# Second attention: the order of its copies, and softmax sums inverted once per head and query instead of once per output value

## The chip, the cores and the metric

The kernel runs on one core of a Trainium2 chip. Its metric is the time of one execution on the device, in microseconds (us), taken as the median of several runs. A core has five engines with their own queues: TensorE (PE in the profile, its weight loads PEld), VectorE (DVE), ScalarE (ACT), GpSimd (POOL) and SyncE (SP, which issues DMAs). Each engine works through its own instructions in order, and the engines wait for each other on semaphores.

## The reference

Two layers on x of 128 sequences x 64 positions x 128 features. Each layer is a cross attention to ctx (also 128x64x128) with 16 heads of 8 features, then a mixture of experts. The first layer has 32 experts of which 4 are chosen; the second has 8 of which 2 are chosen. The part that the change touches is the attention of the second layer:

```
x = x + L0_xattn(layernorm(x), ctx);  x = x + L0_ffn(layernorm(x))
x = x + L1_xattn(layernorm(x), ctx);  x = x + L1_ffn(layernorm(x))
# L1_xattn
Q, K, V = q @ Wq + bq, k @ Wk + bk, v @ Wv + bv          # split into 16 heads of 8
Q = Q * cos + rotate_half(Q) * sin;  K = K * cos + rotate_half(K) * sin
attn = softmax(Q K^T / sqrt(8))                          # over the 64 keys, per head
out = (attn V, heads side by side) @ Wo + bo
```

## The kernel before

The 8192 rows are 64 tiles of 128 rows. An attention works on two tiles (four sequences) per pass, so each layer has 32 passes. `attention(layer)` is built twice; `bodies` unrolls the first and last passes and loops over the rest. In each engine's program a body i holds work of several neighbouring passes: the numbers in `on(k)` say which (pass i+1's projections stand beside pass i's softmax and pass i-1's output). So the stage is a software pipeline whose order is written out by hand, engine by engine, and the rate is set by the slowest cycle of waits through it.

For the second layer (`layer` = 1) a pass goes as follows. A unit r is a group of four heads (32 features), and there are four units.

- TensorE, `body_with_rotation`: `scores(i)` (L939, queries by keys into U_, four banks) needs the spread keys Kbd and that the exponentials of pass i-1 have been read out of U_; `values(pv)` multiplies the probabilities Pt by the values (L1001) and sums them over keys (L1007, weights `den_of`), both into bank O_; then the four `projections` of the next pass (L1027, L1028; P_ plain, M_ for the rotation); `maxima(i)` turns the row maxima (L951); `turned(i)` makes the scores the other way round (L970) and subtracts the maxima (L982); `rows_turned` (L1057) turns the normalised rows of pass i-3, `next_values` (L1035) makes V, `gate` (L1069) the router's logits of pass i-3, `output` (L1044, L1048) is the product with Wo, and `inputs` (L1020, L1022) turns the inputs of pass i+2.
- VectorE, `body_with_sums`: the row maxima of the scores (L605, four instructions); `divide(pv)`: a reciprocal of the 128x256 sums in O_ (L653), then the product with the values (L655); `weigh` and `rotate` (L661 four times, L672) which make the rotated queries and keys of pass i+1, semaphore `rope`; `combine(i.at(3))`, three additions (L579, L581, L584) which add the first mixture's gathered rows to X; `read_logits` (L628); statistics (L547), `add_output` (L677), `choose` (L641, L645), `moments_of_both` (L563 to L570).
- ScalarE, `body_with_spreads`: `inputs_copied` (L852), `place_values` (L792), `expert_rows` (L811), `normalise` (L838), `keep_top` (L776, L777), `maxima_copied` (L847), `rows_copied` (L783: the turned rows of pass i-3 out of M_, which the gate reads), `spread` of the keys (L766, four instructions, waits for `rope`), `exps` (L746, four instructions, wait for `turned`), `spread` of the queries (L766).
- GpSimd, `body_with_gathers`: gather 0 of pass i+4 (L426, two indirect DMAs; it waits for an addition of `combine`), `scale_both` (L444, L447: the reciprocal roots for both layer norms, waits for `offsets`, L570), then gathers 1, 2 and 3 (two indirect DMAs each).

The sum over keys is laid out for all features: each of the 8 features of a head gets a copy of the head's sum, so 128 partitions x 256 queries hold every sum 8 times.

The constant tensor `fixed` is loaded once at the start by one DMA (L202); `den_of` and `ident` are parts of it. The lines around the reciprocal are:

```
nc.vector.reciprocal(rec, O_[:, 2 * D:4 * D])                      # L653
nc.vector.tensor_tensor(aoT[q], O_[:, 0:2 * D], rec, ALU.mult)     # L655
```

## Time and profile before

| what | us |
|---|---|
| median of 3 runs | 1741.23 (1739.35 to 1749.11) |
| the profiled execution's own time | 1742.33 |
| its span in the profile | 1740.5 |
| busy, of the span: PE, DVE, ACT, POOL | 1376.3, 1184.1, 971.2, 1091.5 |
| second attention, 28 passes from 893.51 to 1253.50 | 359.99 |

The profile shows one execution. Busy time is the time in which an engine worked on at least one instruction, over all stages. A pass of the second attention is counted from one start of the scores (L939) to the next.

### The profile page before, as it was taken

Reading aid. Unit: us, or ns where it says so; the run is one execution under the profiler, and the core shown is the slowest. Engines: PE = TensorE matmul, PEld = TensorE weight load, DVE = VectorE, ACT = ScalarE, POOL = GpSimd, SP = SyncE. Lnnn points to the kernel's source line nnn. Section 1 sums busy time; section 2 is a strip of 40 time slices with the busy share of each in tenths; the row PEclk is TensorE's granted clock in tenths of the full one; section 3 lists DMA queues with packets and bytes.
Section 4 is the critical chain, followed back from the end, with each engine's and each line's share of the span. In section 5 each row is a group of like instructions: output and inputs, shape, how many; then the busy total and the mean of one; then the engine's idle time right before and its main releaser. Section 6 shows DMA issues by size and latency. Waiting matters only on the chain. (4 is left out here: it accounts for less than half of the span.)

```text
span 1740.5 us, 56390 instructions
## 1 busy us (share of the span) xinstructions
PE 1376.3 (79%) x19788; PEld 1060.4 (61%) x19791; DVE 1184.1 (68%) x3530; ACT 971.2 (56%) x2450; POOL 1091.5 (63%) x1338
## 2 busy tenths in 40 slices
PE   5999999649577777777278888888844899999784
PEld 3777777414477676766156666666632678877563
DVE  5888888699577777777268888888868222222165
ACT  3788888436355555554167767667735444444332
POOL 3777787400577777774776677677210777777773
PEclk9999999869899999999589989899965899999988
DMA  4211111000244444443242222222000221221174
GB/s 161 95 39 45 45 37 40 19 5 1 53 110 105 108 104 108 110 103 98 59 163 60 60 63 62 55 63 63 27 13 1 54 54 54 54 55 54 54 232 135
DMA packets 136994, 122.84 MB, mean 71 GB/s; under 512 B 27675, under 2 KB 121915, under 8 KB 136123
## 3 DMA queue, kind: packets, MB, share of 16 engines
q0 software_dynamic: 26624, 56.35, 12.8%
q1 hardware_dynamic: 110078, 64.47, 12.4%
q8 instruction: 65, 1.06, 0.2%
q10 hardware_dynamic: 192, 0.67, 0.1%
q14 instruction: 35, 0.29, 0.1%
HBM read 80.24 MB, written 41.18 MB: 70 GB/s over the span
## 5 line engine op out<-in xcount | busy, mean ns | idle before, releaser
L1577 POOL DMA_INDIRECT arena<-expert_rows,token_of_slot x432 | 415.8, 963 | 282.7 <-issue 221.8
L426 POOL DMA_INDIRECT arena<-slot_results,slot x256 | 250.3, 978 | 101.4 <-issue 71.1
L1968 DVE TENSOR_TENSOR arena<-bank,arena 128x352 f32<-128x352 f32 x144 | 75.4, 524 | 223.7 <-ACT arena L1947 223.7
L1901 PE MATMUL bank<-W,arena 128*128 x576 | 200.4, 472 | 0.9 <-ACT arena L1959 0.9
L1812 POOL DMA_INDIRECT token_results<-arena,slot x144 | 141.1, 980 | 54.2 <-issue 45.4
L452 POOL TENSOR_TENSOR arena<-arena,fixed 128x1024 f32<-128x1024 f32 x64 | 122.6, 1917 | 53.9 <-ACT arena L754 51.6
L1675 PE MATMUL bank<-arena 128*128 128x128 f32 x1152 | 144.0, 279 | 0.0
L1915 PEld LDWEIGHTS bank<-W,arena 128*128 128x128 f32 (+1 forms) x864 | 115.9, 193 | 38.5 <-issue 31.3
L746 ACT ACTIVATE arena<-bank 128x512 f32<-128x512 f32 x256 | 131.3, 598 | 11.4 <-PE bank L982 11.4
L1675 PEld LDWEIGHTS bank<-arena 128*128 128x128 f32 x1152 | 137.1, 195 | 0.2
L1620 PE MATMUL bank<-fixed,arena 128*128 128x128 f32 x288 | 48.0, 290 | 102.2 <-DMA arena<-expert_rows,token_of_slot 102.1
L1915 PE MATMUL bank<-W,arena 128*128 (+1 forms) x864 | 121.9, 277 | 1.8 <-ACT arena L1954 1.8
L1901 PEld LDWEIGHTS bank<-W,arena 128*128 128x128 f32 x576 | 101.0, 195 | 33.9 <-issue 4.7
L1947 ACT ACTIVATE arena<-bank 128x352 f32<-128x352 f32 x144 | 66.7, 463 | 96.6 <-PE bank L1901 96.6
L1770 DVE TENSOR_SCALAR arena<-bank,arena 128x128 f32<-128x128 f32 x288 | 99.0, 344 | 31.2 <-PE bank L1675 31.2
L653 DVE RECIPROCAL arena<-bank 128x256 f32<-128x256 f32 x64 | 112.0, 1751 | 9.8 <-PE bank L1007 9.6
L1505 PE MATMUL bank<-arena 128*128 128x288 f16 (+1 forms) x384 | 86.1, 393 | 39.7 <-DVE arena L1444 21.3
L939 PE MATMUL bank<-arena 32*64 32x256 f32 x2048 | 85.1, 441 | 36.5 <-ACT arena L746 34.8
L766 ACT ACTIVATE arena<-arena,fixed 128x256 f32<-128x256 f32 x256 | 108.8, 508 | 4.1 <-DVE arena L672 4.1
L1731 ACT ACTIVATE arena<-bank,fixed 128x512 f32<-128x512 f32 x72 | 49.4, 687 | 106.8 <-PE bank L1620 106.8
L1953 ACT ACTIVATE arena<-bank 128x256 f32<-128x256 f32 x144 | 55.2, 383 | 92.4 <-PE bank L1926 92.4
L1703 PE MATMUL bank<-W,arena 128*128 x576 | 104.8, 304 | 0.0
(231 smaller groups left out, 3442.5 us busy)
## 6 DMA issues: line engine op xcount, KB each, us to landing
slot_results<-arena SPq DMA_DIRECT2D x72, 256.0 KB, 2.4
arena<-in_ctx SPq DMA_DIRECT2D x64, 128.0 KB, 2.2
expert_rows<-arena SPq DMA_DIRECT2D x64, 128.0 KB
arena<-token_results SPq DMA_DIRECT2D x32, 256.0 KB, 3.5
arena<-expert_rows,token_of_slot POOLq DMA_INDIRECT x432, 2.5
W<-in_w SPq DMA_DIRECT2D x4, 1032.0 KB
X<-in_x SPq DMA_DIRECT2D x32, 128.0 KB, 2.2
arena<-slot_results,slot POOLq DMA_INDIRECT x256
```

Of the source, the lines that this page charges most:

```text
L426: nc.gpsimd.indirect_dma_start(out=gb[i.par][:, to:to + D], out_offset=None, in_=ys, in_offset=bass.IndirectOffsetOnAxis(ap=slot[:, at, k: ...
L452: nc.gpsimd.tensor_tensor(dst[i.par].rearrange("p (b j k) -> p b j k", b=4, j=4), src[i.par].rearrange("p (b k) -> p b k", b=4).unsqueeze( ...
L653: nc.vector.reciprocal(rec, O_[:, 2 * D:4 * D]).then_inc(s["o_recip"], 1)
L746: nc.scalar.activation(Pt[r], U_[r][:, :], ACT.Exp, scale=SCALE).then_inc(s["probs"], 1)
L766: last = nc.scalar.activation(dst[i.par].rearrange("p (b j k) -> p b j k", b=4, j=4)[:, :, j, :], src[i.par].rearrange("p (b k) -> p b k", ...
L1577: nc.gpsimd.indirect_dma_start(out=XE[n % R][:, c * ROW:(c + 1) * ROW], out_offset=None, in_=ts, in_offset=bass.IndirectOffsetOnAxis(ap=to ...
L1675: last = nc.tensor.matmul(H_[2 * i.par + half][:, at:at + P], Wc[i.par][:, c * W1_0 + u * F0:c * W1_0 + (u + 1) * F0], XT[i.par][:, c * P: ...
L1703: last = nc.tensor.matmul(y, HA[pv.par][:, c * P:(c + 1) * P], W0b[:, bass.ds(x_e, 1), :], start=False, stop=True, skip_group_check=True)
L1770: nc.vector.tensor_scalar(GL[i.par][:, at], h[:, c, 0, :], Wc[i.par][:, b:b + 1], LIMIT, ALU.add, ALU.min)
L1812: nc.gpsimd.indirect_dma_start(out=yt[half], out_offset=bass.IndirectOffsetOnAxis(ap=row_of_slot[:, at:at + 1], axis=0), in_=YE[n % 4][:, ...
L1901: last = nc.tensor.matmul(H_[2 * r + u][:, 0:F1], XT[i.par][:, c * P:(c + 1) * P], W1a[:, bass.ds(x_e, 1), u * F1:(u + 1) * F1], start=Tru ...
L1915: last = nc.tensor.matmul(Y_[j.par][:, d * P:(d + 1) * P], AT[d % 2][0:f, k * P:(k + 1) * P], W1b[0:f, bass.ds(x_e, 1), k * P:(k + 1) * P] ...
```

## The change

It has three parts, all in the second attention but for the constants.

Sums. TensorE no longer sums the probabilities for 128x256 outputs. With the weights `den_at` it makes 32 products of 128x32 weights and 64 columns, all accumulated into 128x64 of O_ (row 32r + 4*sq + head holds the sum of unit r, sequence sq). VectorE inverts this 128x64 block (`invert_sums`). ScalarE copies the 128x256 values out of O_ into the new tile `sums` (`values_copied`). TensorE then spreads the 128x64 reciprocals over 128x256 of O_ by four products with the weights `den_to` (`scales_spread`), and VectorE multiplies the copied values by them (`scale_values`, after the rotation). Two semaphores are new, `o_copied` and `o_scales`.

Orders. ScalarE: the spread of the keys stands ahead of `rows_copied`. VectorE: `read_logits` stands inside `combine`, ahead of its last addition. GpSimd: gather 1 stands ahead of `scale_both`. TensorE: `scales_spread(pv)` stands between `maxima(i)` and `turned(i)`. ScalarE: `values_copied(pv)` stands ahead of `maxima_copied(i)`.

Constants. `fixed` gets 256 + 512 more columns of float32 (`den_at`, `den_to`), from 917 to 1685.

```
-            rec = carve(2 * D)
+            rec = carve(S if layer else 2 * D)
+            sums = carve(2 * D) if layer else None
...
-                        if on(4):
-                            gather(i.at(4), 1)
...
+                    def invert_sums(i):
+                        dve.wait_ge(s["o_psum"], i.g + 1)
+                        nc.vector.reciprocal(rec, O_[:, 2 * D:2 * D + S]).then_inc(s["o_recip"], 1)
+                    def scale_values(i):
+                        dve.wait_ge(s["o_scales"], i.n + 1)
+                        nc.vector.tensor_tensor(aoT[i.par], sums, O_[:, 2 * D:4 * D], ALU.mult
+                                                ).then_inc(s["o_normed"], 1)
...
-                            divide(pv)
+                            invert_sums(pv)
...
                             rotate(nx)
+                        if on(-1):
+                            scale_values(pv)
                         if on(3):
-                            combine(i.at(3))
-                        if on(-3):
+                            combine(i.at(3), p3 if on(-3) else None)
+                        elif on(-3):
                             read_logits(p3)
...
+                    def values_copied(i):
+                        act.wait_ge(s["o_recip"], i.g + 1)
+                        nc.scalar.activation(sums, O_[:, 0:2 * D], ACT.Copy).then_inc(s["o_copied"], 1)
...
+                        if on(-1):
+                            values_copied(i.at(-1))
                         if on(0):
                             maxima_copied(i)
+                        if on(1):
+                            spread(nx, Kbd, Kt, "kbd")
                         if on(-3):
                             rows_copied(old)
-                        if on(1):
-                            spread(nx, Kbd, Kt, "kbd")
...
+                        if layer:
+                            for sq in range(4):
+                                for j in range(2):
+                                    at = (2 * sq + j) * 32
+                                    for r in range(UNITS):
+                                        last = nc.tensor.matmul(
+                                            O_[32 * r:32 * r + 32, 256:256 + S], den_at[:, at:at + 32],
+                                            Pt[r][:, 128 * sq + 64 * j:128 * sq + 64 * j + 64],
+                                            start=at == 0, stop=at == 224, skip_group_check=True)
+                            last.then_inc(s["o_psum"], 1)
+                            return
...
+                    def scales_spread(i):
+                        pe.wait_ge(s["o_copied"], i.n + 1)
+                        for sq in range(4):
+                            last = nc.tensor.matmul(O_[:, 256 + S * sq:256 + S * sq + S], den_to[:, P * sq:P * sq + P],
+                                                    rec, start=True, stop=True, skip_group_check=True)
+                        last.then_inc(s["o_scales"], 1)
...
+                        if on(-1):
+                            scales_spread(pv)
+                        if on(0):
                             turned(i)
```

## Rows read from the trace of the kernel before

**Rows 1.** Windows: span, busy time (count) by engine, granted clock, DMA share, GB/s
```profile
893.51:1253.50 359.99, 301.01 (x6631) 226.19 (x6631) 301.21 (x883) 255.77 (x694) 238.32 (x264) 0.92 0.24 70
1049.63:1061.99 12.36, 9.97 (x237) 7.61 (x238) 10.72 (x33) 9.28 (x26) 8.78 (x10) 1.00 0.24 60
1113.09:1127.57 14.48, 12.58 (x238) 8.98 (x238) 11.19 (x34) 9.08 (x26) 9.38 (x11) 0.79 0.22 60
```

**Rows 2.** Timeline of one pass, VectorE: start, duration, line, operation [idle before]
```profile
1051.06 2.48 DVE L605 TENSOR_REDUCE mx<-bank 128x8 f32<-128x512 f32 x4 [0.30 <-PE bank L939]
1053.46 1.74 DVE L653 RECIPROCAL arena<-bank 128x256 f32<-128x256 f32 x1
1055.24 0.42 DVE L655 TENSOR_TENSOR arena<-bank,arena 128x256 f32<-128x256 f32 x1
1055.58 1.65 DVE L661 SCALAR_TENSOR_TENSOR arena<-bank,fixed 128x256 f32<-128x256 f32 x4
1057.27 0.69 DVE L672 TENSOR_TENSOR arena<-arena 128x512 f32<-128x512 f32 x1
1059.63 0.17 DVE L628 COPY arena<-bank 128x16 f32<-128x16 f32 x1
1060.82 0.42 DVE L677 TENSOR_TENSOR X<-bank,X 128x256 f32 x1 [0.52 <-PE bank L1048]
1063.16 2.48 DVE L605 TENSOR_REDUCE mx<-bank 128x8 f32<-128x512 f32 x4
```

**Rows 3.** The same pass on ScalarE and TensorE (PEld is a weight load)
```profile
1050.69 1.10 PE L1001 MATMUL bank<-arena,Vp 128*32 128x64 f32 x64
1051.60 1.05 PE L1007 MATMUL bank<-arena,fixed 128*32 128x256 f32 x16
1054.81 1.25 PE L970 MATMUL bank<-arena 32*64 32x128 f32 x63
1055.89 1.13 PE L982 MATMUL bank<-arena,fixed 32*64 32x256 f32 x27
1057.36 0.43 PE L1057 MATMUL bank<-fixed,arena 128*128 128x128 f32 x2 [0.35 <-DVE arena L661]
1057.83 0.38 ACT L783 ACTIVATE arena<-bank 128x256 f32<-128x256 f32 x1 [2.54 <-PE bank L1057]
1058.11 1.69 ACT L766 ACTIVATE arena<-arena,fixed 128x256 f32<-128x256 f32 x4
1058.42 0.52 PEld L1069 LDWEIGHTS bank<-fixed,arena 128*128 128x128 f32 x4 [0.37 <-issue]
1059.71 2.04 ACT L746 ACTIVATE arena<-bank 128x512 f32<-128x512 f32 x4
1061.99 1.12 PE L939 MATMUL bank<-arena 32*64 32x256 f32 x32 [0.97 <-ACT arena L746]
```

**Rows 4.** The timeline near the stage's end, where VectorE waits for the gate's product
```profile
1249.33 0.38 ACT L783 ACTIVATE arena<-bank 128x256 f32<-128x256 f32 x1 [2.29 <-PE bank L1057]
...
1250.48 0.17 DVE L628 COPY arena<-bank 128x16 f32<-128x16 f32 x1 [0.95 <-PE bank L1069]
```

**Rows 5.** Line 1263: count, ns min/median/max, first and last start
```profile
L1263 DVE RECIPROCAL arena<-arena x2: 554/554/555, 344.7 to 1292.1; 128x64 f32<-128x64 f32 x2
```

**Rows 6.** The timeline of a pass at a lower granted clock
```profile
1113.09 2.02 PE L939 MATMUL bank<-arena 32*64 32x256 f32 x32 [0.97 <-ACT arena L746]
1115.15 2.48 DVE L605 TENSOR_REDUCE mx<-bank 128x8 f32<-128x512 f32 x4 [0.87 <-PE bank L939]
1118.75 1.76 DVE L653 RECIPROCAL arena<-bank 128x256 f32<-128x256 f32 x1 [1.12 <-PE bank L1007]
```

**Rows 7.** GpSimd in the pass of rows 2 and 3
```profile
1050.85 1.04 POOL L444 TENSOR_TENSOR arena<-arena,power 128x4 f32<-128x4 f32 x1 [1.82 <-DVE arena L570]
...
1056.14 0.94 POOL L426 DMA_INDIRECT arena<-slot_results,slot  x1 [0.30 <-issue]
1057.39 1.39 POOL L426 DMA_INDIRECT arena<-slot_results,slot  x1 [0.30 <-issue]
...
1063.27 1.05 POOL L444 TENSOR_TENSOR arena<-arena,power 128x4 f32<-128x4 f32 x1 [0.75 <-DVE arena L570]
```

**Rows 8.** The DMA issues of the first 40 us: count, KB each, median us to landing
```profile
fixed<-in_fixed SPq DMA_DIRECT2D x1, 458.5 KB, 6.0
```

More of the change, by code:

```diff
@@ L132, in part_of @@
             return fixed[:, at:at + FIXED[name]]
-        ident, cos, sin, gate_w, max_to, den_of, bias_t, head_of, gate_b = (
-            part_of(n) for n in ("ident", "cos", "sin", "gate_w", "max_to", "den_of", "bias_t", "head_of", "gate_b"))
+        ident, cos, sin, gate_w, max_to, den_of, den_at, den_to, bias_t, head_of, gate_b = (
+            part_of(n) for n in ("ident", "cos", "sin", "gate_w", "max_to", "den_of", "den_at", "den_to", "bias_t", "head_of", "gate_b"))
         bias_r = part_of("bias_r").rearrange("p (l d) -> p l d", l=2)
@@ L513, in body_with_gathers @@
                             gather(i.at(4), 0)
+                        if on(4):
+                            gather(i.at(4), 1)
                         if (on(-2) or on(2)) and i.n > -2:
                             scale_both(i.at(-1), slice(0 if on(-2) else 2, 4 if on(2) else 2))
-                        if on(4):
-                            gather(i.at(4), 1)
                         if i.n == -3:
@@ L571, in moments_of_both, with combine @@
                                                 ).then_inc(s["offsets"], 1)
-                    def combine(i):
+                    def combine(i, logits_of):
                         q = i.par
@@ L582, in combine @@
                                                 ).then_inc(s["row_sum"], 1)
+                        if logits_of is not None:
+                            read_logits(logits_of)
                         hold(dve, s["row_sum"], i.n * 2 + 2)
```

8 lines of the change are left out of this document (6 added, 2 removed).

## The prediction

> **What bounds the kernel now.** I read the page's slices first (no engine is full in the second attention), then the windows of its passes, then the timeline of single passes, since an average over the stage does not say which wait ends last. The windows: 28 passes take 359.99 us, 12.86 us each, at a mean granted clock of 0.92; a pass at the clock 1.00 can still take 12.36, and the one at 0.79 takes 14.48 [rows 1]. DVE and PE are both busy for 84% of it.
>
> The timeline shows a cycle on DVE [rows 2]. From one reduction of the scores (1051.06) to the next (1063.16) there are 12.10 us: reduction 2.40 (start to start), reciprocal 1.78, product 0.34, weighing 1.69, rotation to the reading of the logits 2.36 (the sum L672 and the three additions lie in it), and from that reading to the next reduction 3.53. 2.40 + 1.78 + 0.34 + 1.69 + 2.36 + 3.53 = 12.10. In it DVE waits only 0.52, ahead of L677. A second cycle is as long: L672 ends at 1057.96, ACT spreads the keys (1058.11), then comes to the exponentials (1059.71), which free the scores' banks for L939 at 1061.99; the reduction can follow 1.17 later [rows 2, 3]. So both DVE's own work and the road from the rotation over ACT to the scores hold the pass, and what stands ahead of the rotation is on both: the reciprocal is the longest single instruction there.
>
> At a lower clock the pass grows by waits on PE: scores last 2.02 instead of 1.12, the reduction waits 0.87, the reciprocal 1.12 more [rows 3, 6].
>
> **The change part by part.** Each price is per pass.
>
> Reciprocal, 128x256 to 128x64: the trace has this operation at 554 ns from SBUF [rows 5]; a quarter of 1.74 [rows 2] would be 0.44. Bounds 0.44 and 0.55; I take 0.55, of which 0.07 overlaps the next instruction as 2.48 against 2.40 does: 0.48 in place of 1.78, gain 1.30.
>
> Product L655 (0.34 start to start [rows 2]): it leaves the place ahead of the rotation and stands behind it, where DVE will have to wait for the logits anyway (below), so it costs nothing there; without that cover it costs 0.34 to 0.42. Gain ahead of the rotation 0.34.
>
> Sums on PE: 16 records of 256 columns (L1007, 1.05) go, 64 of 64 columns come, the shape and count of L1001 (1.10) [rows 3]. Difference +0.05, bounds -0.1 and +0.3. It stands ahead of the reciprocal, which DVE reaches only after its reductions; at full clock it is covered.
>
> Values copied on ACT: one 128x256 copy out of PSUM, 0.38 as L783 [rows 3]. ACT waited 2.54 ahead of that L783, so its time is free. The new wait is for the reciprocal; behind it on ACT stand the copy of the maxima, the keys and the exponentials, none of which can go earlier than the rotation but the maxima, which come about as late.
>
> Spread of the reciprocals on PE: 4 products, 8 records, weights 128x128. L1069 has 4 such loads in 0.52 [rows 3], so 8 take 1.04. Lower bound 0.52 (if the load of a pair hid), upper 1.72 (four times the 0.43 of the two records of L1057). I take 1.04. Its wait: reduction 2.40 + reciprocal 0.55 + copy 0.38 + 0.05 = 3.38 after the reduction's start. Behind it on PE stand the turned scores, 1054.81 to 1057.02 = 2.21 [rows 3], then the turned rows, 0.43. So the scores are turned 3.38 + 1.04 + 2.21 = 6.63 after the reduction's start and the rows at 7.06, some 0.3 less if the weight loads run ahead as they do now.
>
> Keys ahead of the turned rows on ACT: rotation done at 2.40 + 0.48 + 1.69 + 0.69 = 5.26, keys from 5.36 (0.10: the row shows 0.15 with L783 in between; bounds 0.03 and 0.15), 1.60 to the next instruction [rows 3], so at 6.96 ACT takes the turned rows. That is where PE just has them ready. This is the part with a price of its own: the gate now comes after the keys. From the start of L783 to the reading of the logits by a waiting DVE are 1.15 [rows 4]. So the logits are read at 8.11, where DVE's own work (5.26 + 0.34 + 1.75 for the additions up to L628's place) would reach that point at 7.35.
>
> Logits ahead of the last addition: the addition (0.42 or so, the shape of L677) slips behind the reading, where DVE waited 0.52 for the output product, which itself waits for that reading [rows 2]. I take zero; bounds -0.1 and +0.42. So reading to reduction stays 3.53.
>
> GpSimd: gather 1 passes ahead of L444, two indirect DMAs, 2 x 1.25 = 2.50 from start to start [rows 7]. All eight gathers and L444, L447 fill 1050.85 to 1063.27 less 0.75 of waiting = 11.67 [rows 7]. That is what the order gives GpSimd: no wait of 0.75. But L447 comes later for ACT's normalisation, and that has a slack of about a microsecond (the copy of the values behind it is wanted at 2.95). Zero taken, up to +0.45.
>
> The new pass at full clock: 2.40 + 0.48 + 1.69 + 0.69 + 0.10 + 1.60 + 1.15 + 3.53 = 11.64, against 12.10. The gain of 1.64 ahead of the rotation is cut to 0.46 since the cycle now runs over ACT, the turned rows and the gate. The scores come at 6.96 + 0.28 + 2.28 = 9.52 [rows 3], so the reduction (11.64) stands 2.12 behind them instead of 1.17: a scores product at the lower clock (2.06 to the reduction [rows 6]) is then hidden.
>
> Lower clock: in the worst pass the reciprocal comes 5.66 after the scores [rows 6]; the new chain wants it at 2.12 + 2.40 = 4.52, so 1.14 is lost where 14.48 - 12.10 = 2.38 is lost now. On average now 0.76 is lost, 0.32 of the worst; 0.32 x 1.14 = 0.36. So 12.00 if the clock falls as often as now, 11.64 if never. PE gets more to do in a shorter pass, its wait of 0.97 ahead of the scores shrinks, and I take 11.85.
>
> A sentence by itself: the Trainium skill (TensorE: Matmul & The Clock Gate, What's actually happening) says that the throttled clock is the default and activity releases it; by that rule alone the passes would come to 11.64. The trace agrees so far as 0.79 and 1.00 occur in passes of the same work [rows 1], and bears out no more.
>
> Start: `fixed` grows by 384 KB from 458.5 KB, which took 6.0 us to land [rows 8]. Bounds 0 and 5.0 (in proportion); TensorE's first product needs it, but the first layer norm runs beside it, so I take 1.0.
>
> Sum: 28 x (12.86 - 11.85) = 28.2, less 1.0, = 27.2. The passes before 893.51 and after 1253.50 are left at zero, as is the first attention. The profiled execution took 1742.33 (span 1740.5 and 1.8 around it): 1715.1. It lies 1.1 above the median shown; from 1741.23 the forecast is 1714.
>
> **The rivals.** (a) Full clock throughout: passes of 11.64, 28 x 1.22 = 34 less 1 gives 1708. For it: less waiting on PE. Against it: the fall to 0.79 came in passes whose PE was busy 12.58 of 14.48.
>
> (b) A new wait takes over: PE's road to the turned rows. At 7.06 it is already level with the 6.96 at which ACT is free. With the upper price of the spread, 1.72, the rows come at 7.74, the pass is 12.42; or GpSimd's 11.67 grows by one more stretched gather (1.39 against 0.94 [rows 7]) to 12.12. Middle 12.25: 17 less 1, 1725. The stretched gather starts while DVE's L672 runs; the Trainium skill (SBUF — State Buffer, Who interferes with whom) says that a DVE instruction with two SBUF inputs and a GpSimd instruction that reads SBUF block each other, and the trace agrees with 1.39 against 0.94.
>
> (c) No change: the road over gate and logits costs another 0.8 to 1.2 that no row shows (a late copy on ACT, the logits read after the output is wanted). Pass 12.7 to 12.9: 1740. Against it: every step has a row.
>
> (d) Slower: the middle of the pass falls to the lower clock, because PE now waits for the copied values and then loads weights for short products, just ahead of the turned scores. Then spread and turned scores double: 3.38 + 2 x (1.04 + 2.21) = 9.88, exponentials to scores 2.28, and 2.06 to the reduction: 14.22. It decides from the point where (12.86 - 11.85) / (14.22 - 11.85) = 43% of the passes run so; with two thirds the mean is 13.4 and the time 1741 + 28 x 0.57 + 1 = 1758. Against it: the projections just ahead are dense.
>
> **How the numbers follow.** Forecast 49%, (a) 20%, (b) 18%, (c) 7%, (d) 6%. About 0.5% (8.7 us) is what a measurement can tell from no change. Faster: forecast, (a) and (b) but for a point, 86%; same 8%; slower 6%. The range: 1703 takes in (a) with the lower bounds; 1733 takes in (b) at its upper bound (28 x 0.44 less 1 to 5 for the start, 1730 to 1734). Outside it (c), (d) and a little below: 15 to 20%.
>
> **What would show it.** A reciprocal of 0.45 to 0.56 in place of L653; the reading of the logits now waits for the gate, 0.5 to 1 us in each pass, and that wait is the mark of the new cycle; the reduction no longer waits for the scores, which stand some 2 us ahead; the time from reduction to reduction 11.6 to 12.0; PE's spread near 1.0; the mean granted clock 0.92 or more. Wrong if ACT waits for the turned rows after the keys (then (b)), if GpSimd has no wait left and ACT's L838 waits for it (then (b)), if the clock falls between the maxima and the turned scores (then (d)), or if the first passes start over 3 us later.

## The result: 5 us came of the 27 that were forecast

| kernel | median us (runs) | ratio to before, 95% interval |
|---|---|---|
| before | 1745.7 (15) | |
| after | 1739.3 (15) | 0.9972 [0.9960, 0.9984] |
| best version found (run 14 of the experiments) | 1719.7 (4), before beside it 1743.6 (11) | 0.9861 [0.9846, 0.9876] |

The changed kernel is 0.28% faster, some 5 us; the forecast was 1714 us and the range ended at 1733. Three single executions of the experiments (run 5: 7162 us, run 7: 3816, run 10: 3322) are left out of the ratios below but not out of the medians; without it the median of run 10 is 1723.5 and not 1725.2, the other two move by 0.1.

The profiled execution of after took 1744.78 (span 1742.9) and is the slowest of its 15, 5.5 above their median; that of before (1742.33) is 3.4 below its own median. So the two traces are compared by stretches, not by their ends, and what the trace of after shows as lost is some 5 us more than a usual execution loses.

### The profile page after: what moved, and what is told of

It reads as the page before. It is cut to its first block and busy times, and to the rows that moved or that the text cites. A ratio compares the mean times of both kernels' runs of the same rounds, so it can differ in the third digit from the quotient of the medians.

```text
span 1742.9 us, 60018 instructions
## 1 busy us (share of the span) xinstructions
PE 1395.9 (80%) x21580; PEld 1099.6 (63%) x21583; DVE 1141.1 (65%) x3530; ACT 987.3 (57%) x2482; POOL 1093.7 (63%) x1338
## 3 DMA queue, kind: packets, MB, share of 16 engines
q1 hardware_dynamic: 110078, 64.86, 12.4%
q8 instruction: 70, 1.15, 0.3%
## 5 line engine op out<-in xcount | busy, mean ns | idle before, releaser
L1815 DVE TENSOR_SCALAR arena<-bank,arena 128x128 f32<-128x128 f32 x288 | 98.9, 343 | 31.8 <-PE bank L1720 31.3
L1665 PEld LDWEIGHTS bank<-fixed,arena 128*128 128x128 f32 x288 | 30.8, 143 | 117.1 <-DMA arena<-expert_rows,token_of_slot 90.7
L1817 DVE TENSOR_SCALAR arena<-bank,arena 128x128 f32<-128x128 f32 x288 | 98.2, 341 | 0.0
```

What stands on the lines that cost most here:

```text
L1815: nc.vector.tensor_scalar(GL[i.par][:, at], h[:, c, 0, :], Wc[i.par][:, b:b + 1], LIMIT, ALU.add, ALU.min)
L1817: last = nc.vector.tensor_scalar(LN[i.par][:, at], h[:, c, 1, :], Wc[i.par][:, b + 1:b + 2], LIMIT + 1.0, ALU.add, ALU.min)
```

## The profile after

The windows of the same 240 us in the middle of the stage: span, busy time (count) of PE, PEld, DVE, ACT and POOL, granted clock, DMA share, GB/s. Before:

```profile
1000.00:1240.00 240.00, 201.03 (x4393) 151.10 (x4390) 202.94 (x591) 170.33 (x464) 161.31 (x179) 0.92 0.22 59
```

After:

```profile
1000.00:1240.00 240.00, 220.97 (x5723) 180.39 (x5725) 184.96 (x628) 189.98 (x511) 169.19 (x186) 0.99 0.23 62
```

TensorE is busy for 92% of it (84% before) and its granted clock rose from 0.92 to 0.99, nearly always its upper level, 2.4 GHz; DVE has less to do. The gain is there and not where the stage begins and ends. An interval is the time from one start of the scores to the next, and interval n is what pass n takes. From the starts of the scores (L962 after, L939 before), 32 per kernel:

| stretch of the traces, us | before | after | difference |
|---|---|---|---|
| span's start to the first scores | 865.4 | 871.1 | +5.7 |
| six intervals from there | 79.74 | 88.08 | +8.3 |
| 25 intervals behind them (mean) | 320.39 (12.82) | 303.96 (12.16) | -16.4 |
| last scores to the end of the span | 475.0 | 479.8 | +4.8 |

Of the first row the start explains 0.8: the first scores of the first attention stand at 20.7 in place of 19.9. `fixed` came 6.9 us after its issue [rows 8]:

```profile
fixed<-in_fixed SPq DMA_DIRECT2D x1, 842.5 KB, 6.9
```

The rest is execution to execution. In the two experiments below whose code is that of before up to there, the first scores of the stage came at 868.6 and 870.0, in those built on after at 868.9 to 872.8. Run 9, whose sums in the first passes are those of after, takes 83.46 for the first six intervals, in an execution at its median (1738.3): some 4.6 of the 88.08 are therefore likely to belong to this slow execution. Of the last row all lies ahead of the next stage's first product: 30.9 from the last scores to there in place of 26.2, and then 448.8 in both.

A usual pass of after on DVE [rows 2], in the columns start, duration, engine and line, operation, tiles and shapes, and the idle time before it with what ended it:

```profile
1060.40 2.48 DVE L608 TENSOR_REDUCE mx<-bank 128x8 f32<-128x512 f32 x4 [0.22 <-issue]
1062.81 0.55 DVE L663 RECIPROCAL arena<-bank 128x64 f32<-128x64 f32 x1
1063.27 1.56 DVE L675 SCALAR_TENSOR_TENSOR arena<-bank,fixed 128x256 f32<-128x256 f32 x4
1064.86 0.69 DVE L686 TENSOR_TENSOR arena<-arena 128x512 f32<-128x512 f32 x1
1065.47 0.41 DVE L668 TENSOR_TENSOR arena<-arena,bank 128x256 f32<-128x256 f32 x1
1068.96 0.18 DVE L631 COPY arena<-bank 128x16 f32<-128x16 f32 x1 [1.94 <-PE bank L1111]
1072.44 2.48 DVE L608 TENSOR_REDUCE mx<-bank 128x8 f32<-128x512 f32 x4
```

The reciprocal fell to 0.55. The logits (L631) wait 1.94 for the gate, where 0.5 to 1 had been foreseen. From reduction to reduction there are 12.04. The same pass on ScalarE and TensorE [rows 3]:

```profile
1063.38 0.38 ACT L863 ACTIVATE arena<-bank 128x256 f32<-128x256 f32 x1 [0.53 <-DVE arena L663]
...
1065.59 1.71 ACT L782 ACTIVATE arena<-arena,fixed 128x256 f32<-128x256 f32 x4 [1.55 <-issue]
1067.72 0.38 ACT L799 ACTIVATE arena<-bank 128x256 f32<-128x256 f32 x1 [0.42 <-PE bank L1099]
```

```profile
1063.82 1.10 PE L1052 MATMUL bank<-arena,fixed 128*128 128x64 f32 x8 [0.44 <-ACT arena L863]
1064.86 1.30 PE L993 MATMUL bank<-arena 32*64 32x128 f32 x60
...
1067.24 0.44 PE L1099 MATMUL bank<-fixed,arena 128*128 128x128 f32 x2
...
1070.31 1.12 PE L962 MATMUL bank<-arena 32*64 32x256 f32 x32
```

TensorE waits for the copied values, spreads (1.04 to the next start), turns the scores, and has the rows turned at 7.28 after the reduction's start. ACT is free of the keys at 6.90, waits 0.42 for them and takes them at 7.32. That is the mark which the prediction gave for "ACT waits for the turned rows after the keys". The scores (1070.31) stand 2.13 ahead of the next reduction and wait for nothing, as forecast. In each of the ten passes of this kind between 1030 and 1150 GpSimd waits 0.4 to 0.7 for VectorE, so its own work does not set them.

Now the passes that are not usual. Pass 2 (counted from 0), which is written out once ahead of the loop and so is run once, on TensorE:

```profile
901.48 1.01 PE L1033 MATMUL bank<-arena,fixed 128*32 128x64 f32 x49
907.22 0.65 PE L1033 MATMUL bank<-arena,fixed 128*32 128x64 f32 x15 [4.73 <-issue]
907.80 1.22 PE L1069 MATMUL bank<-arena,Wm 128*128 128x256 f32 x2
```

In the midst of the 64 records of the new sums TensorE stands still for 4.73 us and waits for nothing that the profile shows; the projections after it run at the lower clock (1.22 for two, 0.70 in a usual pass), and the interval is 18.04 in place of 13.14. Such holes of 1.87 and 1.95 stand in passes 3 and 5 (the loop's first turn), and of 0.93 and 0.91 near the end; before has none above 0.6. The page has a DMA queue of kind "instruction"; before and after:

```profile
q8 instruction: 65, 1.06, 0.2%
```

```profile
q8 instruction: 70, 1.15, 0.3%
```

It moved 70 packets instead of 65, 23 instead of 19 of them between 860 and 1290; between 959.0 and 1230.8, while the loop repeats, it moved none. The profile counts 60018 instructions instead of 56390. The DMA queues within the hole, 902.4 to 907.3:

```profile
q1 hardware_dynamic: 82, 1.85, 88.5%
q0 software_dynamic: 75, 0.18, 9.8%
q8 instruction: 1, 0.02, 1.3%
```

The load of the second expert weights (q1) keeps the 16 DMA engines busy, and the one packet of the instruction queue starts at 904.9 and ends at 905.9; TensorE goes on at 907.22. The same order stands at every hole. The 17 traces of this case have 63 stands of TensorE over 0.8 us with nothing waited for in this stage (860 to 1300), and each of them ends 1.20 to 1.66 us after the end of a packet of this queue, whose packets are mostly 3 to 10 us apart there. So what TensorE lacks in a hole is what that queue brings, by its kind instructions; this rests on the order in time at 63 of 63 holes, no run delayed a packet by itself.

One slow pass of 14.81 lies in the middle. It begins on GpSimd:

```profile
1007.83 0.95 POOL L427 DMA_INDIRECT arena<-slot_results,slot  x1 [2.09 <-issue]
```

```profile
1012.82 0.88 ACT L854 ACTIVATE arena<-X,arena 128x128 f32 x2 [1.83 <-POOL arena L448]
```

```profile
1014.37 1.36 PE L1052 MATMUL bank<-arena,fixed 128*128 128x64 f32 x8 [1.69 <-ACT arena L863]
1015.66 2.01 PE L993 MATMUL bank<-arena 32*64 32x128 f32 x64
```

A gather starts 2.09 late; so the roots (L448), ACT's normalisation, behind it in ACT's queue the copied values, and TensorE's spread come late; and after TensorE had stood idle (1012.67 to 1014.37) its granted clock fell, at 1015.1 (2.01 for the 64 records that take 1.3 to 1.4 at full clock). Before has the same pause of GpSimd twice:

```profile
997.94 0.94 POOL L426 DMA_INDIRECT arena<-slot_results,slot  x1 [2.10 <-issue]
...
1179.80 0.94 POOL L426 DMA_INDIRECT arena<-slot_results,slot  x1 [2.15 <-issue]
```

Last, the sums of pass 31, behind which only the end of the stage comes:

```profile
1274.40 1.91 PE L1024 MATMUL bank<-arena,Vp 128*32 128x64 f32 x64 [0.33 <-issue]
1276.01 2.01 PE L1033 MATMUL bank<-arena,fixed 128*32 128x64 f32 x64
1279.18 1.08 PE L1052 MATMUL bank<-arena,fixed 128*128 128x64 f32 x8 [1.16 <-ACT arena L863]
```

Where nothing is beside it, the new chain (sums, here at the lower clock, reciprocal, copy, spread, product) is longer than one reciprocal of 1.74 [rows 2]: from the start of these values (L1024) to the addition of the pass's output (L691, 1283.42) it takes 9.02, in before 5.73 (L1001 to L677). That is 3.3 of the 4.7 by which the end of the stage is longer.

## The experiments

Three theories stood at the start. A: the new form of the sums costs time where its instructions run for the first time, and in the loop TensorE's road (wait for the copied values, spread, turned scores, turned rows) sets the pass. B: what the first passes lose is given back later, or TensorE's road is not what binds. C: GpSimd's loop (addition, gathers, roots, normalisation) sets it. All medians stand beside runs of before on the same chip (1743.3 for runs 1 to 4, 1744.7 for 5 to 8, 1744.4 for 9 to 12, 1743.6 for 13 to 15), and after itself beside 1745.7, so where a few us decide, the ratios are compared. "First six" and "mean" are the intervals of the scores, as above.

| run | median us | ratio, 95% interval | first six | mean of 25 | end |
|---|---|---|---|---|---|
| 1 split sums | 1752.3 | 1.0056 [1.0036, 1.0075] | 80.37 | 12.88 | 475.1 |
| 2 orders only | 1771.2 | 1.0156 [1.0135, 1.0177] | 81.83 | 13.66 | 473.5 |
| 3 sums only | 1778.7 | 1.0193 [1.0172, 1.0215] | 88.04 | 13.62 | 480.5 |
| 4 old sums in passes run once | 1736.2 | 0.9964 [0.9948, 0.9981] | 79.26 | 12.43 | 474.7 |
| 5 late load | 1737.5 | 0.9957 [0.9942, 0.9971] | 77.41 | 12.25 | 482.5 |
| 6 old sums in passes 0 to 2 | 1739.2 | 0.9972 [0.9958, 0.9987] | 79.55 | 12.16 | 481.2 |
| 7 spread late | 1747.0 | 1.0019 [1.0003, 1.0035] | 79.90 | 12.59 | 477.0 |
| 8 = 6 and 7 | 1747.5 | 1.0020 [1.0004, 1.0036] | 79.79 | 12.54 | 477.2 |
| 9 GpSimd's order back | 1738.5 | 0.9968 [0.9956, 0.9979] | 83.46 | 12.24 | 478.1 |
| 10 = 7, product behind | 1725.2 | 0.9891 [0.9869, 0.9913] | 80.78 | 11.68 | 478.6 |
| 11 old sums in 0 to 2 and 31 | 1736.1 | 0.9959 [0.9943, 0.9975] | 77.25 | 12.25 | 480.8 |
| 12 = 11, late load | 1740.1 | 0.9975 [0.9963, 0.9987] | 77.06 | 12.38 | 477.7 |
| 13 product behind alone | 1738.9 | 0.9972 [0.9961, 0.9984] | 82.31 | 12.23 | 478.2 |
| 14 = 10, late load | 1719.7 | 0.9861 [0.9846, 0.9876] | 74.13 | 11.80 | 480.2 |
| 15 = 14 and 11 | 1724.6 | 0.9894 [0.9879, 0.9909] | 77.56 | 11.94 | 474.1 |

**1. The kernel before with its sums in pieces.** 32 products of 64 columns for the 8 of 256, nothing else.

```
+for sq in range(4):
+    for j in range(2):
+        for r in range(UNITS):
+            matmul(O_[32*r:32*r+32, 256+64*sq:256+64*sq+64], den_of[:, 32*j:32*j+32],
+                   Pt[r][:, 128*sq+64*j:128*sq+64*j+64], start=(j == 0), stop=(j == 1))
```

> The kernel before, with one edit: in the second attention the eight sum products of 256 columns are written as 32 of 64 columns (48 more TensorE records and as many weight loads per pass, same result, same waits). Theory A (instruction supply: in unrolled passes, whose code runs for the first time, TensorE stands still in the middle of the sums because its instructions are not there yet; the changed kernel showed 4.73, 1.87 and 1.95 us of it, and none before): the same holes appear here, at least two over 1 us before the second turn of the loop, none later, and the time is 4 to 10 us longer than before. Rival B (the holes come from the new waits between TensorE, VectorE and ScalarE): no hole over 1 us with nothing waited for, time within 3 us of before.

Slower by 0.56%, 9 us by the medians, with holes of 2.49 in pass 2, 1.08 and 1.45:

```profile
902.35 0.44 PE L1009 MATMUL bank<-arena,fixed 128*32 128x64 f32 x7 [2.49 <-issue]
```

So the holes come with the number of TensorE's instructions, without any new wait or new data. The holes sum to 5.0 and the pass means hardly move (12.88 against 12.82). The profiled execution (1747.8) is the fastest of its seven, 5.5 above that of before, and 3.2 of this lies ahead of the stage; where the 9 us of the medians lie the one trace doesn't show.

**2. The kernel before with the three orders** (keys ahead of the turned rows, logits inside the additions, gather 1 ahead of the roots).

> The kernel before with the three order edits alone (keys ahead of the turned rows on ScalarE, the logits read inside the combination on VectorE, gather 1 ahead of the reciprocal roots on GpSimd), sums and reciprocal as before. Theory A (the cycle of the changed kernel runs over rotation, keys, turned rows, gate, logits): with the long reciprocal and product still ahead of the rotation a pass is 2.40 + 1.78 + 0.34 + 1.69 + 0.69 + 0.10 + 1.60 + 1.15 + 3.69 = 13.4 us against 12.9 now: 10 to 20 us slower than before. Rival B (the orders are free and only the sums matter): within 4 us of before.

28 us slower where 10 to 20 were expected: 13.66 per pass, at a granted clock of 0.88, no holes. The orders without the shorter reciprocal are a loss.

**3. The changed kernel with the old orders.**

> The changed kernel with the three order edits taken back; the 128x64 inversion, the copy and the spread stay. Theory A (TensorE's road over the spread and the turned scores ends 7.1 us after the reduction's start; with the turned rows ahead of the keys on ScalarE the keys, exponentials and scores all wait for it): 7.1 + 0.28 + 1.60 + 2.28 + 1.17 = 12.4 us a pass at full clock against 12.16 measured in the changed kernel: 5 to 12 us slower than the changed kernel, so about as fast as before. Rival B (orders free): within 3 us of the changed kernel.

35 us slower, with passes of 13.62; 12.4 had been expected. The sums alone lose more than the orders alone, and together they gain. A pass at full clock:

```profile
1107.85 1.12 PE L960 MATMUL bank<-arena 32*64 32x256 f32 x32 [1.53 <-ACT arena L760]
1109.02 2.48 DVE L606 TENSOR_REDUCE mx<-bank 128x8 f32<-128x512 f32 x4 [0.53 <-PE bank L960]
...
1115.02 1.31 PE L1003 MATMUL bank<-arena,fixed 32*64 32x256 f32 x31
...
1116.74 0.38 ACT L797 ACTIVATE arena<-bank 128x256 f32<-128x256 f32 x1 [3.02 <-PE bank L1097]
...
1118.62 2.04 ACT L760 ACTIVATE arena<-bank 128x512 f32<-128x512 f32 x4
...
1120.80 2.01 PE L960 MATMUL bank<-arena 32*64 32x256 f32 x32 [1.51 <-ACT arena L760]
```

From scores to scores, 12.95, the cycle runs through TensorE's whole queue to the turned rows, then ACT's copy of them (waited for 3.02), the keys behind it and the exponentials. The rows are taken 7.72 after the reduction's start, where 7.1 had been reckoned. With the rows' copy ahead of the keys, what the spread adds to TensorE's road delays the keys, the exponentials and the scores too. The rest goes with the clock: the next pass starts at the lower level (scores 2.01), has a mean of 0.89 and takes 14.36, and from 1040 on such long and short passes come in turn. The expectation had no term for that.

**4, 6, 11. The old form of the sums where code is run once**: in the passes 0 to 2 and 27 to 31, in 0 to 2 alone, and in 0 to 2 and 31. The first of them:

```
-if layer:
+if layer and not isinstance(i.n, int):      # i.n is a number in passes written out once
```

> The changed kernel, but the unrolled passes (values of passes 0 to 2 and 27 to 31) use the sums, reciprocal and product of the kernel before; only the loop's passes use the new ones. All orders as changed. Theory A (instruction supply): the two holes of 4.73 and 1.87 us in unrolled passes go, the one of 1.95 in the loop's first turn stays or shrinks; against it the eight unrolled passes each lose the shorter reciprocal, 0.5 to 1.3 us. Net 2 to 8 us faster than the changed kernel. Rival B (holes from the waits): the same holes or other waits in their place, 3 to 8 us slower than the changed kernel.

> The changed kernel with the old sums, reciprocal and product in the values of passes 0 to 2 alone (the unrolled head); the loop and the unrolled tail use the new ones. Theory A (supply of instructions): as in the run with both ends old, the six first passes take about 79 us instead of 88; the last passes stay at 11.6 to 12.2 instead of 13.5 to 14.1: 7 to 10 us faster than the changed kernel. Rival B (what the head gains is given back in the loop's first turn, where the new code is fetched then): 4 us or less.

> The changed kernel with the old sums, reciprocal and product in passes 0 to 2 and in the last pass, 31. Theory A (in the drain nothing hides the longer road sums, reciprocal, copy, spread, product: from the last scores to the end of the stage the kernel before took 23.8 us, the changed one 28.6): the drain is 3 to 5 us shorter than with the new sums there, and the time 3 to 5 us below the run with the old head alone, about 1735. Rival B (the drain's 4.8 us are the granted clock's chance): no difference to the run with the old head.

The hole of 4.73 and the interval of 18.04 are gone in all three, and the first six fall from 88.1 to between 77.3 and 79.6. The medians fall by 3.1, 0.2 and 3.2 us only, by the ratios 1.4, 0 and 2.3 with intervals that overlap that of after; 7 to 10 us had been expected of run 6. Smaller holes are found elsewhere: 1.01, 1.27, 1.58 and 1.78 near the end with the old form in passes 0 to 2, and the passes 28 to 30 take 14.12, 14.07 and 13.55 where it also stands in 27 to 31. But in run 6 the mean of the 25 later intervals is 12.16 as in after, so nothing of the 8.5 is given back there: its trace is 6.1 shorter than that of after, in an execution at its median, while that of after is 5.5 above its own. So a usual execution of after is likely to lose less in its first passes than its trace shows. Theory B holds for this remedy only in that the time does not gain; why is not shown, since these programs are not longer (59162 to 59727 instructions, 66 to 68 packets of the instruction queue). Run 11 was to shorten the end by 3 to 5 us against run 6; it is 480.8 against 481.2, so the old form in pass 31 did not do it.

**5, 12. The load of the second expert weights moved.** It stood beside passes 2 and 3 (SyncE issues it at 899.07) and now stands ahead of the last stores.

```
-if layer:
-    sp.dma_start(W1a, a["w13_1"]).then_inc(expert_in, 16)
-    sp.dma_start(W1b, a["w2_1"]).then_inc(expert_in, 16)
 ...
+if layer: (the same two)
 for n in range(ITERS - STORE_LAG, ITERS):
```

> The changed kernel, with the two loads of the second mixture's weights (4.5 MB) issued after the loop's loads instead of ahead of them. Theory A (the 4.73 us hole lies beside that load, and the instructions come by DMA through the same engines): the first hole shrinks to the size of the others, 1.5 to 2 us, the time is 2 to 4 us shorter than the changed kernel. Rival B (the hole is set by the number of instructions alone): the holes stay at 4 to 5, 1.9 and 1.9 us.

> The run before, with the second mixture's weights loaded behind the loop as well. Theory A (the load of 4.5 MB ahead of the loop slows the first passes by itself, beyond the holes): 1 to 3 us faster than the run without it. Rival B (it only lengthened the holes, which are gone here): no difference.

Pass 2 falls from 18.04 to 12.27, its hole from 4.73 to 1.33; the first six to 77.41. The median is 1.8 us below after, the intervals of the two ratios overlap. In the same stretch as above, 902.4 to 907.3, q1 moves nothing and the instruction queue has one packet again, from 903.0:

```profile
q0 software_dynamic: 102, 0.20, 15.1%
q8 instruction: 1, 0.02, 1.2%
```

So the long hole was a hole of 1.3 like the others, stretched while the two big transfers ran. Of the six kernels with the new sums in the head and the load beside it, after and the runs 3, 9, 10 and 13 have 4.4 to 5.0 there and run 7 has two holes, 0.94 and 2.45; the two with the late load (5, 14) have 1.33 and 1.16. With the old form in the head as well nothing more is gained (1740.1 against the 1736.1 of run 11, the intervals overlap), and a hole of 2.79 appears in pass 28, beside the load where it now stands: the trace has 0.9 to 1.0 of the DMA engines busy from 1224 to 1236, the hole ends at 1231.0.

**7, 8. TensorE's spread behind the turned rows**, alone and with 6.

```
-if on(-1): scales_spread(pv)
 if on(0):  turned(i)
 if on(-3): rows_turned(p3)
+if on(-1): scales_spread(pv)
```

> The changed kernel with TensorE's spread of the reciprocals moved behind the turned scores and the turned rows (it stood ahead of them); VectorE wants it only after the rotation. Theory A (in the loop's passes the road reduction, reciprocal, copy, spread, turned scores, turned rows ends 7.1 to 7.3 us after the reduction's start, behind the 6.96 at which ScalarE has spread the keys, and so sets the pass): that road ends by 6.5, ScalarE no longer waits for the turned rows, the pass goes from 12.16 to about 11.85, time 5 to 8 us shorter than the changed kernel. Rival B (the road is only level with the keys, and the rest of the pass is VectorE's tail): within 2 us. Rival C (the spread now comes too late for the product on VectorE): VectorE waits for it and the time grows.

> Both edits together: old sums in the unrolled head, and the spread behind the turned rows. Theory A on both: the gains add, 8 for the head and 5 to 8 for the spread, 12 to 16 us faster than the changed kernel, about 1724 us. If only the head's gain is real: 7 to 10 us.

7.7 us slower than after: passes of 12.31 and 12.56 in turn. The timeline of one:

```profile
1097.56 0.88 ACT L854 ACTIVATE arena<-X,arena 128x128 f32 x2 [2.17 <-POOL arena L448]
...
1101.85 0.42 DVE L668 TENSOR_TENSOR arena<-arena,bank 128x256 f32<-128x256 f32 x1 [2.14 <-PE bank L1052]
```

The product (L668) now waits 2.14 for the late spread, and queued behind it on DVE are the additions on which GpSimd's gathers wait; so the roots and ACT's normalisation are late, 2.17. Theory C, but made by this edit: DVE was stopped in the wrong place. Run 8, of which 12 to 16 us had been expected, has the same passes and the same time, 1747.5.

**9. GpSimd's order of before, in after.**

> The changed kernel with GpSimd's order taken back: the reciprocal roots (scale_both) ahead of gather 1, as in the kernel before. Theory A (GpSimd is beside the chain in the steady passes but late once or twice, where ScalarE's normalisation waits 1.8 us for it and a pass takes 14.8): the roots come earlier, the slips of 13.4 and 14.8 go, steady passes unchanged at 12.1: 1 to 4 us faster than the changed kernel. Rival B (with the old order GpSimd waits for the statistics in each pass, and its 11.67 us of work then exceed the pass): passes of 12.3 or more, 3 to 8 us slower.

No difference that can be measured: 1738.5, mean 12.24. The two slow passes, which were expected to go, stay (14.77 and 14.98).

**10. Spread late and the product behind the second addition**, so that DVE waits where nobody waits for it.

```
 def combine(i, logits_of, scale_of):
     (two additions)
+    if scale_of is not None: scale_values(scale_of)
     if logits_of is not None: read_logits(logits_of)
     (last addition)
```

> The run with the late spread, and on VectorE the product with the spread reciprocals moved behind the second addition of the combination. In the run with the late spread alone VectorE waited 2.1 us for the spread ahead of the additions, GpSimd's gather waited for these, its roots came late and ScalarE waited 2.2 to 2.5 us for them: passes of 12.44. Theory A (that loop over GpSimd was the whole loss, and TensorE's road does set the changed kernel's pass): VectorE's additions are on time again, passes of 11.8 to 11.9, 5 to 8 us faster than the changed kernel. Rival B (GpSimd's own work, 11.67 and the stretched gathers, is the floor): passes of 12.0 to 12.2, within 3 us of the changed kernel.

1725.2 (1723.5 without the one execution named above): 14 us less than after, by the ratios too. Its windows, and a pass on DVE, then on the other two:

```profile
1000.00:1240.00 240.00, 226.51 (x6028) 186.06 (x6020) 193.38 (x643) 194.82 (x532) 165.36 (x184) 1.00 0.23 61
```

```profile
1047.15 2.48 DVE L610 TENSOR_REDUCE mx<-bank 128x8 f32<-128x512 f32 x4 [0.27 <-issue]
...
1053.94 0.42 DVE L670 TENSOR_TENSOR arena<-arena,bank 128x256 f32<-128x256 f32 x1 [0.49 <-PE bank L1054]
1055.17 0.17 DVE L633 COPY arena<-bank 128x16 f32<-128x16 f32 x1 [0.81 <-PE bank L1113]
...
1058.65 2.48 DVE L610 TENSOR_REDUCE mx<-bank 128x8 f32<-128x512 f32 x4
```

```profile
1052.34 1.71 ACT L784 ACTIVATE arena<-arena,fixed 128x256 f32<-128x256 f32 x4 [0.91 <-DVE arena L688]
1053.95 0.36 ACT L801 ACTIVATE arena<-bank 128x256 f32<-128x256 f32 x1
```

```profile
1050.23 1.36 PE L995 MATMUL bank<-arena 32*64 32x128 f32 x64
...
1052.62 0.44 PE L1101 MATMUL bank<-fixed,arena 128*128 128x128 f32 x2
1052.89 1.00 PE L1054 MATMUL bank<-arena,fixed 128*128 128x64 f32 x8
```

TensorE goes from the maxima straight to the turned scores, 3.08 after the reduction's start where after begins them at 4.46, and has the rows at 5.91. ACT takes them at 6.80, right behind the keys and without a wait. DVE's wait for the gate is 0.81. The pass is 11.50 from reduction to reduction: this is the cycle of 11.64 that the prediction had worked out for full clock. From scores to scores the passes take 11.4 and 11.9 in turn, 11.65 on the mean. What makes every second one longer is not shown. A rival for it is GpSimd: between 1010 and 1150 it waits for another engine only once (0.3), and in 7 of 12 passes ACT's normalisation waits for its roots, up to 1.3 us. So it has no slack left here, and a faster version would meet it next.

**13. The product behind the second addition alone.**

> The changed kernel, with the product of the values by the reciprocals set behind the second addition of the rotation, and TensorE's spread left ahead of the turned scores. Theory A (TensorE's road: the wait for the copied reciprocals plus the spread stand ahead of the turned scores, and the turned rows then come 0.2 to 0.4 after ACT is free, so the pass is 12.16): the move of the product alone takes nothing from that road, so passes stay at 12.1 to 12.2 on the mean, the time within 3 us of the changed kernel, 1736 to 1742, and ACT still waits 0.2 to 0.4 for the turned rows in each pass. Rival B (the product ahead of the additions holds back the rotation's sum for GpSimd and the rest of DVE): the gain of the kernel with both moves comes from this one; passes 11.7 to 11.8, time 1725 to 1729.

1738.9 and 12.23, as after. ACT still waits 11.0 us in 24 passes for the turned rows. So DVE's order was not what held after; the spread ahead of the turned scores was, and the product's move only makes its removal affordable (7 against 10).

**14. The late load on top of both, and 15. with the old form in passes 0 to 2 and 31.**

> Both moves (spread behind the turned rows, product behind the second addition), and the load of the second expert's weights late, ahead of the last stores. The profile of both moves still has a hole of 5.04 us in TensorE's sums in pass 2 and its six first intervals take 80.8 where 79.7 is the kernel before and 77.4 the changed kernel with the late load. Theory A (the holes are instructions that come late, beside the load; gains add): holes 1.2 to 1.8 in place of 5.04, the six first intervals 76 to 78, time 3 to 4 us less than with both moves, 1721 to 1723. Rival B (a gain in the first passes is given back, as the hole goes elsewhere or the rest waits for GpSimd): time 1724 to 1727.

> Both moves, the late load, and the old form of the sums (16 products of 256 columns, reciprocal over 128x256, no spread) in passes 0, 1, 2 and 31 only, which are written out once each and run once; all passes of the loop keep the new form. Theory A (each instruction that runs for the first time costs, so fewer of them in the passes written out save the rest of the holes): six first intervals 76 to 77, the last scores to the next stage 24 to 25 in place of 28.6, time 4 to 8 us less than with both moves alone, 1717 to 1721. Rival B (holes move on, as in the runs with the old form in passes 0 to 2): no less than with both moves, 1724 to 1728.

The late load now gives 3.8 to 5.5 us (1719.7 against 1723.5 or 1725.2; the intervals of the two ratios just touch), where on after it gave 1.8; the first six fall from 80.8 to 74.1, below before's 79.7. The hole of pass 2 was 5.04 and is

```profile
901.74 0.43 PE L1035 MATMUL bank<-arena,fixed 128*32 128x64 f32 x15 [1.16 <-issue]
```

The old form in the head then loses 5 us again: its passes 1 and 2 take 13.10 and 13.22 where the new form's take 10.78 and 12.14, and pass 28 takes 16.78 with a hole of 2.13 beside the load. Theory A was wrong there, as it was for 12: fewer instructions in the head don't pay.

## Why the prediction was wrong

Two terms failed: the price of the sums, taken from the loop and put at nothing for the passes that run once, and TensorE's road to the turned rows, taken as no longer than ACT's. The parts below are read from the trace of after, the slowest of its 15 executions, and add up to more than a usual execution loses. By the medians and ratios of the experiments the road is worth 14 us (run 10), and the long hole 2 to 3 us in after (run 5) and 4 to 5 in run 14.

**The size of the sums on TensorE.** "Difference +0.05, bounds -0.1 and +0.3" and "The passes before 893.51 and after 1253.50 are left at zero". The price was read off the durations of L1001, and in the loop it is right (1.10 for 64 records). It left out how such a number of instructions reaches the engine where the code runs for the first time, which the stands behind the packets of the instruction queue show. In the 28 passes of the prediction (after: scores 2 to 30, 351.40 in place of 359.99, forecast 331.8) the passes 2, 3 and 5 take 18.04, 14.98 and 14.88: 12.4 above three passes of 11.85. Of these 8.5 are the three holes themselves; that the rest (the lower clock behind them, above all) follows from them is argued. It is the largest part of the 19.6 that are missing in this trace, but not in the medians: in run 9 the three take 18.26, 12.11 and 12.87, 7.7 above, and in run 5 12.27, 12.96 and 11.96, 1.6 above, for a gain of 2 to 3 us. Run 1 shows the holes with nothing changed but the number of products (ratio 1.0056), run 5 that the transfer beside it made the long one.

**"At 7.06 it is already level with the 6.96 at which ACT is free."** The marks: TensorE's rows came at 7.28, ACT was free at 6.90 and waited 0.2 to 0.4. Of the 0.22 by which the rows are late against the sum, 0.17 are the turned scores, taken at 2.21 and now 2.38 to the start of the turned rows. Of the 0.40 by which the pass shown (12.04) exceeds 11.64, 0.36 are the rows taken at 7.32 in place of 6.96, 0.09 the gate (1.24 in place of 1.15), less 0.05 in the tail. The prediction named the rival (b) and its mark, and took the two roads for equal; a cycle whose two roads are equal by the sum has no slack for either. The step that was not made is the question of who needs the spread early: nobody before DVE's product, which can stand late. Runs 7, 10 and 13 give its price: with the spread and the product both late the mean falls from 12.16 (or 12.23) to 11.68, in 28 passes 13 to 15 us, and the median by 14. In after's own passes the loss was partly hidden by the clock: 23 usual passes of the 28 have a mean of 11.97, close to the forecast's 11.85, but only since the clock was 0.99 instead of 0.92; at full clock 11.64 was due. On the reading of the clock the forecast was too careful, on the road too bold, and the two offset each other; that the usual pass came out near 11.85 is luck.

**GpSimd "zero taken, up to +0.45".** GpSimd has a pause of 2.1 between two gathers twice within the stage, in before as in after. In before the passes with it take 12.58 and 13.24, no more than their neighbours; in after ACT's copy of the values, which TensorE's spread waits for, is queued behind the normalisation that needs GpSimd's roots, so passes of 14.81 and 13.36 follow: 4.5 above two of 11.85. This is (b) and (d) in one pass, and the sentence on the normalisation's slack ("about a microsecond") had the row but asked only for the usual pass.

These make 12.4 + 4.5, and 2.8 in the 23 others: 19.6 of 28 x 1.01. The end, left at zero, is 4.8 longer in the trace, all of it between the last scores and the next stage; in the runs with the new form in pass 31 the end is 477 to 483, with before's 473 to 475; with the old form in pass 31 it is 474 to 481. So a few microseconds there are likely, and their cause beyond the longer chain shown above is not settled.

**Right:** reciprocal 0.55; copy free; spread 1.04 (1.04); start 1.0 (0.8); copied values to the spread at 3.42 (3.38); the reduction no longer behind the scores, which stand 2.1 ahead of it (2.12); the clock. The cycle itself, 11.64, came out in size (11.50 in the pass shown, run 10) once TensorE's road was out of the way; that the mean is 11.65 is partly luck, since the sum had no alternation of 11.4 and 11.9; and with the long hole gone as well the gain is 24 us of the 27.

On the two pages of the Trainium skill that were weighed. After's granted clock is 0.99, and it falls to the lower level within or behind idle time of TensorE (at 905.8 in the hole of 4.73, at 922.9 and 950.2 behind the next two, at 1015.1 behind the 1.69 of the slow pass). The rule of the Trainium skill (TensorE: Matmul & The Clock Gate, What's actually happening) that activity releases the throttle agrees with that. It gave 1708 by itself, which the terms above undid. In after 10 of 147 gathers between 1000 and 1240 take 1.43 in place of 0.95, and each of them starts 0.07 behind the start of an addition of 128x512 out of SBUF on VectorE (L580); one gather that starts only 0.03 behind such an addition takes 0.94. The rule of the Trainium skill (SBUF — State Buffer, Who interferes with whom) agrees with the ten. That set no usual pass of after, in which GpSimd still waited for VectorE.

**Left open.** Why some packets of the instruction queue come late and others do not, and why holes come near the end when the head is relieved (6, 11, 12, 15); what the holes are in an execution other than the profiled one. What makes GpSimd's pause of 2.1 is open too, but not where it stands: in all 17 traces it lies ahead of the 402nd and of the 514th indirect DMA that GpSimd issues, whatever stands around them. So it goes with the place or the count in GpSimd's own program, not with the engines beside it. A version with ACT's copy of the values ahead of the normalisation was not tried, nor one with fewer products for the new sums.

## What to carry to other kernels

When one instruction on a cycle is shortened by work on another engine, place that work by its consumer: late in the producing engine's queue, and move the instruction that waits for it behind everything that others wait for; both moves were needed here, one alone gave 0 and -8 us. If the sum makes two roads equal, assume that the longer one by its row sets the pass and look for what can leave it. And count instructions, not only their durations, where code is written out and runs once: many short ones can cost microseconds there, more if a large transfer runs beside them. Before a loss is read from one trace, look where its execution lies among the others.

## What the runs showed of the hardware

- TensorE can stop for 0.8 to 5.0 us between short matmuls without waiting for any semaphore. It came with more instructions (none above 0.6 in before; 2.49, 1.08 and 1.45 with the same sums in four times the pieces) and in passes run for the first time; the longest (4.73, and 5.04 in run 10) fell to 1.33 and 1.16 when two large loads no longer ran beside it. Each of 63 such stands ended 1.20 to 1.66 us after the end of a packet of the DMA queue of kind "instruction", which is silent while the loop repeats.
- GpSimd paused 2.00 to 2.30 us between two indirect DMAs, twice within the stage, in all 17 kernels: always ahead of its 402nd and its 514th, 163 to 191 us apart. The pass then took 12.16 in place of 11.9 with the spread placed late (run 10), and 14.81 in place of 12.4 in after.
- An indirect DMA of GpSimd took 1.43 in place of 0.95 in ten of 147 cases in after, each started 0.07 behind the start of a VectorE addition of 128x512 out of SBUF.
- The granted clock over the same 240 us was 0.92 before, 0.99 after and 1.00 in run 10, with TensorE busy 84, 92 and 94% of the time; with the orders alone 0.88 at 83%. Run 7 had 0.99 at 87%, run 3 0.94 at 86%, so over such a stretch the two do not simply go together.
